# Causal attention in one pass over both head parities, or in one pass for each

### What is the reference?

```python
# H1 = 32 heads of 16, one shared key head and value head; x of the whole is (1, 1024, 512)
B, S = x.shape[:2]
qkv = layernorm(x) @ Wqkv
scores = einsum('bqhd,bkd->bhqk', q, k) * scale
scores = where(causal, scores + alibi, NEG_INF)
probs = softmax(scores, axis=-1)
attn = einsum('bhqk,bkd->bqhd', probs, v).reshape(B, S, H)
x = x + layernorm(attn @ Wo)
# fourth block, on xf = layernorm(x)
base = xf @ base_W.T
top_vals, top_idx = top_k(xf @ gate_W.T, 2)
x = x + layernorm(base + lora_out)
```

### What was edited?

The order of the slots of a tile of queries is turned: all key tiles for the even heads (p = 0), then all key tiles for the odd heads (p = 1); before, both parities of a key tile followed one another. The value sums then need one bank of PSUM (5) in place of two (5 and 6), and bank 6 becomes a third bank for scores; in the last tile of queries there are five such banks, before there were four. The sums of each half are copied to SBUF by an instruction of their own, placed before the fourth exponential of the slot behind that half; before, one instruction copied both halves, a slot later. For the last tile the steps turn0 and norm0 come in the middle of the tile, and the steps behind them somewhat earlier among the slots of the fourth block. Waits are changed to match.

```diff
--- before.py
+++ after.py
@@ -54,7 +54,7 @@
 BIAS_ROWS = 6
 QHI, QLO = BIAS_ROWS, BIAS_ROWS + 2 * D1
 VW = 32
-S1_BUFS, S2_BUFS, P_BUFS = 3, 2, 12
+S1_BUFS, S2_BUFS, P_BUFS = 3, 3, 12
 LEAD, DELAY = 3, 3
 EARLY_FROM = 3
 
@@ -149,7 +149,7 @@
 
 
 
-    slots = [[t, kb, p, None, None, None] for t in range(NT) for kb in range(t + 1) for p in range(2)]
+    slots = [[t, kb, p, None, None, None] for t in range(NT) for p in range(2) for kb in range(t + 1)]
     scores = len(slots)
     for e in range(2 * (NT + 3)):
         slots.append([None, None, None, None, None, e])
@@ -180,6 +180,8 @@
         enter.append(at)
         busy |= set(range(at, at + 6))
         at += 6
+    halfway = enter[:NT - 1] + [start[NT - 1] + NT + 1]
+    busy.add(halfway[NT - 1])
     turn3 = []
     for t in range(NT):
         at = max(enter[t] + 8, start[NT - 1])
@@ -189,23 +191,29 @@
         turn3.append(at)
 
     for t in range(NT):
-        slots[(t + 1) * (t + 2) + 1][4][0].append((t, "copy"))
+        for q in range(2):
+            slots[start[t] + (q + 1) * (t + 1)][4][3].append((t, f"copy{q}"))
         if t < NT - 1:
             steps = (("turn0", 0, 4), ("norm0", 1, 2), ("turn1", 1, 4), ("norm1", 2, 2), ("turn2", 2, 4),
                      ("high", 3, 1), ("low", 3, 3), ("project0", 4, 0), ("project1", 4, 1), ("project2", 4, 2),
                      ("project3", 4, 3), ("stats", 5, 1), ("apply", 6, 0))
             steps3 = (("stats3", -1, 1), ("norm3", 0, 0), ("turn3", 0, 4), ("high3", 1, 1), ("low3", 1, 3))
         else:
-            steps = (("turn0", 0, 4), ("norm0", 0, 4), ("turn1", 1, 4), ("norm1", 1, 4), ("turn2", 2, 4),
-                     ("high", 2, 4), ("low", 2, 4), ("project0", 3, 4), ("project1", 3, 4), ("project2", 3, 4),
-                     ("project3", 3, 4), ("stats", 3, 4), ("apply", 4, 0))
+            steps = (("turn0", halfway[t] - enter[t], 4), ("norm0", halfway[t] - enter[t], 4),
+                     ("turn1", 0, 4), ("norm1", 0, 4), ("turn2", 2, 0),
+                     ("high", 2, 0), ("low", 2, 0), ("project0", 3, 0), ("project1", 3, 0), ("project2", 3, 0),
+                     ("project3", 3, 0), ("stats", 3, 0), ("apply", 3, 4))
             steps3 = (("stats3", -2, 4), ("norm3", -1, 4), ("turn3", 0, 4), ("high3", 0, 4), ("low3", 0, 4))
         for step, after, place in steps:
             slots[enter[t] + after][4][place].append((t, step))
         for step, after, place in steps3:
             slots[turn3[t] + after][4][place].append((t, step))
     assert turn3[NT - 1] + 1 < scores + 2 * (NT - 1)
-    return (slots, [sum(at < e for at in turn3) for e in enter], [sum(e < at for e in enter) for at in turn3])
+    turned3_before = [[sum(at < e for at in turn3) for e in half] for half in (halfway, enter)]
+    projected_before = [sum(e < at for e in enter) for at in turn3]
+    normed_before = [2 * p + (projected_before[NT - 2] == NT - 1 and p == NT - 1 and halfway[NT - 1] < at)
+                     for p, at in zip(projected_before, turn3)]
+    return slots, turned3_before, projected_before, normed_before
 
 
 def build(nc, A, out):
@@ -326,8 +334,9 @@
         GATE, UP, Y1 = psum[:, 0, :], psum[:, 1, :], psum[:, 2:6, :]
         QP, KVP, STKT = [psum[:, 0, :], psum[:, 1, :]], psum[:, 7, 0:2 * D1], [psum[:, 4, :], psum[:, 5, :]]
         S1 = [psum[:, b, :] for b in (2, 3, 7)]
-        S2 = [psum[:, b, :] for b in range(4)]
-        PV, BG = psum[:, 5:7, :], psum[:, 4, :]
+        S2 = [psum[:, b, :] for b in (0, 1, 6)]
+        S2_LAST = [psum[:, b, :] for b in (6, 0, 1, 2, 3)]
+        PV, BG = psum[:, 5, :], psum[:, 4, :]
         O3, L3 = [psum[:, b, :] for b in (0, 1, 5, 6)], [psum[:, 2, 0:LG], psum[:, 3, 0:LG]]
         HT = psum[:, 7, 0:2 * P]
 
@@ -369,7 +378,7 @@
             sem, ("l3_done", "gap_ready", "gap_exp", "hs_ready", "ht_done", "ht_hi_ready", "ht_ready"))
         out_sem = sem("out_sem")
 
-        slots, turned3_before, projected_before = attention_slots()
+        slots, turned3_before, projected_before, normed_before = attention_slots()
         pieces = [score_pieces(t) for t in range(NT)]
         s1_order = row_maxima_order()
         s1_use = {item: use for use, item in enumerate(s1_order)}
@@ -390,7 +399,7 @@
             return S1[use % (S1_BUFS if use >= s1_first else 2)]
 
         def s2_bank(use):
-            return S2[use % (S2_BUFS if use < last_use else 4)]
+            return S2[use % S2_BUFS] if use < last_use else S2_LAST[(use - last_use) % len(S2_LAST)]
 
         def cols(t):
             return slice(t * P, (t + 1) * P)
@@ -945,11 +954,12 @@
 
 
             def back(t, step):
-                if step == "copy":
-                    act.wait_ge(pv_done, batch_base[t] + 2 * (t + 1))
+                if step in ("copy0", "copy1"):
+                    q = int(step == "copy1")
+                    act.wait_ge(pv_done, batch_base[t] + (q + 1) * (t + 1))
                     if t:
-                        act.wait_ge(bg_o, 2 * t)
-                    act.activation(o_sb[:], PV, ACT.Copy).then_inc(o_read, 1)
+                        act.wait_ge(bg_o, 2 * (t - 1) + q + 1)
+                    act.activation(o_sb[:, q], PV, ACT.Copy).then_inc(o_read, 1)
                 elif step == "high":
                     act.wait_ge(bg_a, t + 1)
                     if t:
@@ -1382,13 +1392,13 @@
 
             def s2_piece(use, t, kb, p, g):
                 dst = s2_bank(use)
-                if use < last_use + 2:
+                if use < last_use + S2_BUFS:
                     if use >= S2_BUFS:
                         pe.wait_ge(p_ready, use - S2_BUFS + 1)
-                elif use < last_use + 4:
+                elif use < last_use + len(S2_LAST):
                     pe.wait_ge(s1_read, len(s1_order))
                 else:
-                    pe.wait_ge(p_ready, use - 4 + 1)
+                    pe.wait_ge(p_ready, use - len(S2_LAST) + 1)
                 diagonal = kb == t
                 ins = pe.matmul(dst, kt[:, p, cols(kb)], qt[:, 4 * g:4 * g + 4, cols(t)],
                                 start=True, stop=not diagonal, skip_group_check=True)
@@ -1399,10 +1409,10 @@
 
             def values(batch, t, kb, p):
                 pe.wait_ge(p_ready, 4 * batch + 4)
-                if kb == 0 and p == 0 and t:
-                    pe.wait_ge(o_read, t)
+                if kb == 0 and t + p:
+                    pe.wait_ge(o_read, 2 * t + p)
                 for g in range(4):
-                    ins = pe.matmul(PV[VW * g:VW * (g + 1), p, :], vals[:, kb, :],
+                    ins = pe.matmul(PV[VW * g:VW * (g + 1), :], vals[:, kb, :],
                                     probs[:, (4 * batch + g) % P_BUFS, :], start=(kb == 0), stop=(kb == t),
                                     skip_group_check=True)
                 ins.then_inc(pv_done, 1)
@@ -1410,13 +1420,12 @@
             def back(t, step):
                 if step in ("turn0", "turn1"):
                     q = int(step == "turn1")
-                    if q == 0:
-                        pe.wait_ge(o_read, t + 1)
-                        if t:
-                            pe.wait_ge(delta_ready[2], t)
-                        if turned3_before[t]:
-                            pe.wait_ge(nt_ready[3], turned3_before[t])
-                    else:
+                    pe.wait_ge(o_read, 2 * t + q + 1)
+                    if q == 0 and t:
+                        pe.wait_ge(delta_ready[2], t)
+                    if turned3_before[q][t]:
+                        pe.wait_ge(nt_ready[3], turned3_before[q][t])
+                    if q == 1:
                         pe.wait_ge(bg_o_read, 2 * t + 1)
                     for i in range(4):
                         ins = turn(BG[:, i * P:(i + 1) * P], o_sb[:, q, i * P:(i + 1) * P])
@@ -1437,6 +1446,7 @@
                         ins.then_inc(y_done[2], 1)
                 elif step == "turn3":
                     pe.wait_ge(delta_ready[2], projected_before[t])
+                    pe.wait_ge(bg_o_read, normed_before[t])
                     pre_turn(3, t)
 
             def experts(e):
```

### What does the profiler show before the change?

The page is one execution under the profiler, slowest core; times in us unless marked ns, Lnnn a source line. Parts: engine busy times, 40 slices in busy tenths (PEclk is TensorE's granted clock), DMA queues, the critical chain, the costliest instruction groups (busy, mean ns, idle before and its releaser), DMA issues.

```text
span 847.4 us, 10309 instructions
## 1 busy us (share of the span) xinstructions
PE 788.8 (93%) x3920; PEld 541.6 (64%) x3920; DVE 494.2 (58%) x913; ACT 373.1 (44%) x639; POOL 247.1 (29%) x216
## 2 busy tenths in 40 slices
PE   4999998899999899999899899999999999999984
PEld 3558887777787678777788555655545453345773
DVE  4455875445312455544476787787877777153654
ACT  3344556232333423321534345555555656785112
POOL 0114556554365664432500300022001003020124
PEclk9999999999999999999999899999999999999998
DMA  9712001422223222210000110001000000000011
GB/s 330 308 64 113 1 1 38 165 75 85 102 75 112 74 93 94 74 38 2 0 2 2 52 39 3 1 3 49 2 1 1 2 1 2 12 0 1 1 38 62
DMA packets 11697, 44.86 MB, mean 53 GB/s; under 512 B 1952, under 2 KB 2848, under 8 KB 10368
## 3 DMA queue, kind: packets, MB, share of 16 engines
q1 hardware_dynamic: 11648, 44.21, 14.7%
HBM read 41.84 MB, written 2.10 MB: 52 GB/s over the span
## 4 chain that ended last, share of the span: by engine, by line
PE 75%; DVE 11%; issue 4%; ACT 4%; POOL 3%; DMA 1%; SPq 1%; POOLq 0%; ACTq 0%; PEldq 0%; DVEq 0%
PE psum L1153 10%; PE psum L1155 9%; PE psum L1154 9%; PE psum L1393 9%; PE psum L1405 8%; PE psum L1293 8%; DVE hid_lo L576 6%; PE psum L1158 6%; PE psum L1213 3%; PE psum L1182 3%; PE psum L1184 3%; PE psum L1183 3%; PE psum L1296 2%; PE psum L1396 2%; DMA wo_raw<-in_wo 1%
## 5 line engine op out<-in xcount | busy, mean ns | idle before, releaser
L989 ACT ACTIVATE probs<-psum 128x512 f32<-128x512 f32 x288 | 164.6, 602 | 122.9 <-PE psum L1393 80.4
L679 DVE TENSOR_REDUCE rowmax<-psum 128x1 f32<-128x512 f32 (+3 forms) x304 | 186.5, 657 | 52.6 <-PE psum L1296 35.1
L1008 POOL TENSOR_TENSOR rstd<-ve,mhalf 128x1 f32<-128x1 f32 x64 | 37.3, 582 | 349.3 <-DVE ve L500 341.1
L1393 PE MATMUL psum<-qt,kt 128*128 128x512 f32 x288 | 127.9, 464 | 4.7 <-ACT probs L989 3.9
L576 DVE TENSOR_TENSOR hid_lo<-hid,hid_hi 128x512 fp32r<-128x512 f32 x28 | 75.3, 2690 | 94.4 <-ACT hid_hi L800 94.4
L1293 PE MATMUL psum<-kt,qt 128*128 128x512 f32 (+3 forms) x384 | 126.9, 389 | 0.3
L1043 POOL TENSOR_TENSOR wf_lo<-wf_raw,wf_hi 128x1536 fp32r<-128x1536 f32 x28 | 98.5, 3517 | 85.3 <-ACT wf_hi L800 85.2
L800 ACT ACTIVATE wf_hi<-wf_raw 128x1536 fp32r<-128x1536 f32 x28 | 41.6, 1486 | 132.8 <-PE psum L1155 127.2
L1393 PEld LDWEIGHTS psum<-qt,kt 128*128 128x128 f32 x288 | 53.9, 191 | 70.9 <-ACT probs L989 59.5
L1182 PE MATMUL psum<-mt_hi,wf_hi 128*128 128x512 f32 x224 | 87.7, 391 | 2.0 <-POOL wf_lo L1043 1.7
L1184 PE MATMUL psum<-mt_hi,wf_lo 128*128 128x512 f32 x224 | 87.2, 389 | 0.0
(11 more groups left out here) (154 smaller groups left out, 1323.7 us busy)
## 6 DMA issues: line engine op xcount, KB each, us to landing
wf_raw<-in_wf SPq DMA_DIRECT2D x28, 768.0 KB, 4.3
wo_raw<-in_wo SPq DMA_DIRECT2D x9, 1024.0 KB, 9.5
x<-in_x SPq DMA_DIRECT2D x8, 256.0 KB, 11.1
wq_raw<-in_wq SPq DMA_DIRECT2D x4, 512.0 KB, 7.4
out<-x SPq DMA_DIRECT2D x8, 256.0 KB, 2.0
we_raw<-in_we SPq DMA_DIRECT2D x4, 382.0 KB, 4.0
wkv_raw<-in_wkv SPq DMA_DIRECT2D x1, 1088.0 KB, 4.9
qbias<-in_c_qbias SPq DMA_DIRECT2D x1, 768.0 KB, 6.4
```

The lines of the kernel that those rows point to most:

```text
L679: dve.tensor_reduce(rowmax[:, b, part, q, j:j + nh], s1_bank(use)[:, 0:nh * kw].rearrange("p (h k) -> p h k", h=nh), X, ALU.max)\
L989: act.activation(probs[:, use % P_BUFS, :], s2_bank(use), ACT.Exp).then_inc(p_ready, 1)
L1393: ins = pe.matmul(dst, kt[:, p, cols(kb)], qt[:, 4 * g:4 * g + 4, cols(t)], start=True, stop=not diagonal, skip_group_check=True)
```

### What were the times without the change?

| | before |
|---|---|
| median time, us | 848.21 |
| the profiled execution: its time, us | 849.18 |
| the profiled execution: its span, us | 847.4 |
| TensorE matmul busy, us | 788.8 (93%) |
| VectorE busy, us | 494.2 (58%) |
| ScalarE busy, us | 373.1 (44%) |
| GpSimd busy, us | 247.1 (29%) |
| score matmuls of the second pass (L1393) start, us | 472.2 to 773.8 |

### What did the forecast say?

TensorE was taken to bound the kernel in attention, with only gaps to win: 848.2 - 4.2 (bank, copies) - 1.2 (tail) + 0.6 (ScalarE cost) = 843.4 us, with 839.5 to 848.5 us in 8 cases of 10.

### Did it help?

Change in run time: -1.3%.

The changed kernel took 837.51 us (median of four runs, 836.72 to 839.69) against 849.04 us (845.97 to 850.01) for the kernel before, run beside it: ratio 0.987, 95% interval 0.9845 to 0.9894, so 1.1 to 1.6% faster. I had forecast 843.4 us, and 839.5 to 848.5 us in 8 cases of 10.

What follows compares the result with a forecast made beforehand.

Steps and rivals of the forecast that it cites:

- 4.2 us from the third bank and the two short copies: Attention's score matmuls: a third score bank and two short copies for one of 1.02 us should save some 4.2 us.
- 1.2 us from the tail behind attention: Tail: turn0 and norm0 of the last tile leave the chain, 0.45 + 0.43 us and gaps, saving about 1.2 us.
- 0.6 us for added cost on ScalarE: ScalarE: one more fixed copy cost per tile, and copies waiting for value sums or earlier turns, charged at 0.6 us.
- Its ceiling, 6.3 us: Score matmuls in attention: full cost of the real waits for a score bank, 3.9 + 9 x 0.27 = 6.3 us.
- the 9 waits in which TensorE stood fully idle: Attention: TensorE fully idle because ScalarE had not freed a score bank, 3.9 us in 9 waits.
- 0.27 us for a bare weight load at each: Score matmul after a real wait: next weight load no longer hidden, 0.51 against 0.23 us, about 0.27 more.
- The 59.5 us in which weight loads waited for ScalarE: Time the profile shows beside the score weight load; most was taken as time value sums kept the array busy anyway.
- the share of two thirds: Part of the 6.3 us of score-bank waits that third bank and short copies should remove, some 4.2 us.
- The way to a slower kernel: Half copies make ScalarE wait 16 times, up to 0.5 us, delaying TensorE: 856 us; slower by over 0.5%, chance 0.09.

### Why was the prediction right in its direction and too small?

**The bound and the direction.** That TensorE's stream of matmuls bounds attention, and that only gaps could be won, holds. The kernel went from 849.04 to 837.51 us (ratio 0.987, 0.9845 to 0.9894) with the same 3920 matmuls. Forecast were 843.4 us, with 839.5 to 848.5 in 8 cases of 10. The sum was 4.2 us from the third bank and the two short copies, 1.2 us from the tail behind attention, less 0.6 us for added cost on ScalarE.

**The main cause: the third score bank.** In tiles 0 to 6, between the first value sums of tile 0 and those of tile 7, the kernel before took 248.0 us and the changed one 238.6. With everything of the change kept but the third bank, that stretch took 244.4 us: the bank is worth 5.7 us, more than half of the 9.3. With two banks a score matmul waits until ScalarE has read the bank of two matmuls before. In that stretch 74 weight loads of score matmuls are put down to such a wait with two banks, 44 with three. Directly behind value sums stand 44 of the 74 and 42 of the 44: these wait for the value sums, and cost the same with either number of banks. Of the other 30, two are left with three banks. Matched start by start, the 6 of the 30 in which TensorE stood idle gave 3.2 us, the 24 in which it read as busy 3.4 us, and 0.9 us was lost again elsewhere. The gain grows with the tile, from nothing in tiles 0 to 2 to 3.0 us in tile 6.

**The second cause: where the copy stood, and the order.** Together 3.6 us. Moving the one copy in the kernel before by one place, into time in which ScalarE waited anyway, gave 1.6 us in the stretch, and 848.97 became 846.83 us. In the new order with two banks, the late place of the copies cost 2.3 us; with three banks 0.2 us, which is nothing. Here "late" is the place of the copy in the kernel before, "early" the one it has in the changed kernel. So the early place and the third bank partly cover the same stall: with late copies the bank is worth 246.7 - 238.8 = 7.9 us, with early ones 5.7. The remaining 246.3 - 244.4 = 2.0 us belong to the order of the slots together with the shorter copies; these two were not tried apart, and their cause stays open. In tiles 0 to 2 together it is 1.0 us (62.4 to 61.4), where the place of the copy changes at most 0.1 us in either kernel.

**The step that failed.** The term of 4.2 us for third bank and copies measured 9.3 us. Its ceiling, 6.3 us, was built on the 9 waits in which TensorE stood fully idle (3.9 us), plus 0.27 us for a bare weight load at each. That price was about right: in the kernel before, these nine matmuls start 5.8 us later in all than matmuls between the same neighbours without a wait (an estimate from the medians of its trace). The 59.5 us in which weight loads waited for ScalarE were set aside as time that the value sums kept busy, and that holds for most of it: of the 72 such waits in tiles 0 to 6 (48.4 us), 43 with 36.1 us stood directly behind value sums, and 42 such are still there. What was wrong is that nothing was left over: 20 more waits, 5.7 us, stood behind other matmuls, where TensorE read as busy and the next matmul was late all the same. With two banks in the new order there were 24 of this kind, and the third bank won 3.4 us with them, 0.14 us each. The second fault is the share of two thirds, for which no reason was given: of the 29 waits outside the value sums, 2 are left. A third part was in no term: the 2.0 us of order and shorter copies.

So of the 9.3 us, TensorE's busy time gave 4.8 (241.2 to 236.4 us, summed over tiles 0 to 6) and its idle time only 4.5 (6.7 to 2.2). The Trainium skill warns of this reading in "Perfetto Trace Analysis", section "Identifying the Most-Contended Engine": the busy share of matmuls is no good measure of how near a kernel is to its limit, since matmuls are pipelined. The trace agrees: tile 6 read as 95% busy before (50.38 of 53.19 us) and yet gave up 3.3 us.

**The tail.** Forecast were 1.2 us for the last tile's turn0 and norm0 leaving the chain; measured from the last value sums to the end were 71.1 against 69.6 us, so 1.5. With these and the later steps of that tile back in their old slots the stretch was 71.2 us and the time 839.86 us; a turn and the wait of 0.90 us for its norm stand there again, and the expert work starts 10.77 us behind the sums in place of 9.24. The prediction said that some of the gain would be lost again but took off nothing for it. It was lost elsewhere than it said: the turn now lies in tile 7, which is 0.7 us longer for it (43.9 us without it, 44.6 with it), so the move nets 0.8. That tile 7 took 44.5 us before and 43.9 with all of the change but these steps is a further 0.6 us that no run explains.

**The charge of 0.6 us** for one more copy for each tile and for copies that wait for their own slot's value sums was not seen. Those waits are real, 12 of them with 11.0 us in tiles 0 to 6, but with the copies in a place without them the stretch was no shorter (238.8 against 238.6 us). The way to a slower kernel, ScalarE waiting for value sums 16 times and passing each wait on to TensorE, up to 856 us, did not happen.

**The fifth bank in the last tile** shows no gain: tile 7 took 44.56 us with four and 44.57 with five, in one execution each.

### What carries over to other kernels?

When a stream of matmuls shares banks with a slower reader, count the waits of the weight loads and not only the idle time of the matmul engine, and then sort out those behind a long group of matmuls, which stay (here the value sums, 44 of 74); what is left can be won even where the engine reads as 95% busy. Ask of every odd job on the reading engine (here a copy of 1.02 us) whether it can stand where that engine waits anyway: one place earlier was worth 1.6 us with two banks, and 0.2 us, which is nothing, once a third bank covered it. Gains that cover the same stall don't add up.

The Trainium skill, "Perfetto Trace Analysis", section "Optimization Strategy", gives the sign by which one finds such a place: the same gap coming back on the engine that should be full can mean too few buffers in PSUM. The trace agrees for 30 of the 74 late weight loads with two banks, of which three banks left 2. For the gap that came back most it does not: the 0.84 us in front of the weight load behind the value sums was there 50 times with either number of banks.

### What was not expected of the hardware?

In the stretch behind the last value sums TensorE's granted clock fell in some executions and not in others, which moves the end by about 1.5 us. The changed kernel and the one with two banks run the same instructions there, and took 69.6 us with the fall and 68.1 without it. Windows of the kernel before, then of the same kernel with its copy a place earlier, from 10 us behind the last value sums:

```profile
786.29:796.29 10.00, 8.81 (x47) 7.28 (x46) 5.74 (x20) 1.75 (x4) 2.12 (x3) 1.00 0.00 0
796.29:806.29 10.00, 8.27 (x50) 7.02 (x48) 7.25 (x32) 1.73 (x5) 1.93 (x3) 1.00 0.00 1
806.29:816.29 10.00, 8.70 (x39) 7.11 (x40) 5.22 (x22) 1.97 (x6) 2.72 (x4) 0.83 0.08 28
```

```profile
785.28:795.28 10.00, 8.81 (x47) 7.28 (x47) 5.74 (x20) 1.74 (x4) 2.11 (x3) 1.00 0.00 0
795.28:805.28 10.00, 8.28 (x50) 7.02 (x48) 7.24 (x32) 1.72 (x5) 1.92 (x3) 1.00 0.00 1
805.28:815.28 10.00, 8.70 (x45) 7.21 (x46) 6.61 (x27) 1.97 (x6) 3.40 (x4) 1.00 0.08 29
```

Both read 8.8 and 8.3 us of 10 as busy up to there, at the full clock; in the third window one has a mean granted clock of 0.83 and does 39 matmuls, the other stays at 1.00 (2.4 GHz) and does 45, and both read as 8.70 us busy. The mean hides a stretch at 1.2 GHz. The kernel before in that stretch, then the other at the same distance behind the sums:

```profile
806.71:810.12 3.41, 3.41 (x10) 2.64 (x9) 1.77 (x7) 0.00 (x0) 0.96 (x1) 0.50 0.20 77
```

```profile
805.70:809.10 3.40, 3.40 (x18) 2.81 (x17) 1.80 (x7) 0.20 (x1) 0.99 (x1) 1.00 0.22 82
```

At half the clock it does 10 matmuls in 3.41 us, at the full clock 18 in 3.40, and TensorE reads as fully busy in both. From the last value sums to the end they took 71.1 and 69.5 us. The kernel before, the changed one, and those with late copies, with the last tile's steps as before and with four banks all had this dip in their profiled execution, so their rests compare as they stand; the two with two banks and the one with the early copy had none, and their rests are 68.1 and 69.5 us. (In all of them the clock is low again in the last 10 us, where TensorE has 0.0 to 1.7 us of work.) It enters none of the numbers for tiles 0 to 7, where the granted clock was 1.00 before and after. What sets it off in one run and not in another stays open.
